# A two-layer recurrent and convolutional kernel: x copied during the recurrence into blocks of 128 lanes

### What is the reference?

```
def step(carry, xr):
    h, c = carry
    inp = jnp.concatenate([xr, h], axis=1)
    gates = lax.conv_general_dilated(inp, w_mid, (1,), 'SAME', ...) + b[None, :, None]
    i, f, g, o = jnp.split(gates, 4, axis=1)
    c2 = sigmoid(f) * c + sigmoid(i) * tanh(g)
    h2 = sigmoid(o) * tanh(c2)
    return ((h2, c2), h2)
feats = concatenate([hs_f, hs_b])              # 96 channels
y = einsum('oc,bchw->bohw', w_proj, feats)
yn = (y - mean(y)) * rsqrt(var(y) + EPS)       # over images and pixels
x1 = relu(gamma * yn + beta) + x
```

### Which lines change?

Three parts.

1. `h_rows` gets 128 lanes. `store_h` stores 64 lanes a direction instead of 48, the spare ones with their values of x. `w_proj` has zero rows for those lanes, so `h_in` and `wp` are loaded whole and their clears go.
2. A new tensor `x_parts` in DRAM holds x in 24 unbroken blocks of 128 lanes x 1536 pixels. GpSimd's queue writes it during the recurrence. First two DMAs fill the spare lanes with zeros, read from the zero lanes of `x_steps`. Then, every eight counts of `h_ready` (four steps), two DMAs copy one part's 48 lanes for each half from `x_lanes`, DRAM to DRAM. SyncE waits for all of it (`x_copied`) at the start of the residual.
3. The residual loads each part by one DMA of 128 lanes from SyncE's queue, the first two of them ahead of the mask's small loads. ScalarE issues no loads, and the clears of `x_in` go.

```diff
@@ recurrence, store_h
-                    sp.dma_start(h_rows[two, HC * d:HC * d + HC, e if d == 0 else 1 - e],
-                                 h_new[e][HI * d:HI * d + HC]).then_inc(h_stored[e], 16)
+                    own = slice(HI * d, HI * d + HI)
+                    sp.dma_start(h_rows[two, own, e if d == 0 else 1 - e], h_new[e][own]).then_inc(h_stored[e], 16)
@@ recurrence, end of the GpSimd block
+            none = x_steps[0, HC:HI]
+            zeros = bass.AP(tensor=none.tensor, offset=none.offset, ap=[[0, X_PARTS], [0, 2], [1, 16 * B * W]])
+            for half in range(2):
+                gap = x_parts[:, HI * half + C:HI * half + HI].rearrange("n (s l) x -> n s (l x)", s=2)
+                pool.dma_start(gap, zeros).then_inc(x_copied, 16)
+            for i in range(X_PARTS):
+                pool.wait_ge(h_ready, 8 * i + 1)
+                at = i % HB * PX + i // HB * X1_PART
+                for half in range(2):
+                    pool.dma_start(x_parts[i, HI * half:HI * half + C],
+                                   x_lanes[half, :, at:at + X1_PART]).then_inc(x_copied, 16)
@@ projection
-            sp.wait_ge(gaps_zero, 1)
-            for d in range(2):
-                sp.dma_start(wp[HC * d:HC * d + HC], w_proj[HI * d:HI * d + HC]).then_inc(wp_loaded, 16)
+            sp.dma_start(wp[:], w_proj).then_inc(wp_loaded, 16)
...
-                    sp.dma_start(h_in[n][0:2 * HC], h_rows[BUFS * i + n]).then_inc(h_loaded[n], 16)
+                    sp.dma_start(h_in[n][:], h_rows[BUFS * i + n]).then_inc(h_loaded[n], 16)
...
-            nc.vector.memset(wp[96:128], 0.0).then_inc(gaps_zero, 1)
-            for n in range(BUFS):
-                nc.vector.memset(h_in[n][96:128], 0.0).then_inc(gaps_zero, 1)
@@ residual
-        def load(eng, half, i):
-            n = i % BUFS
-            at = i % HB * PX + i // HB * PART
-            eng.dma_start(x_in[n][64 * half:64 * half + C], x_lanes[half, :, at:at + PART]).then_inc(x_loaded[half][n], 16)
+        def load(sp, i):
+            sp.dma_start(x_in[i % BUFS][:], x_parts[i]).then_inc(x_loaded[i % BUFS], 16)
...
+            sp.wait_ge(x_copied, 16 * (2 * PARTS + 2))
+            for i in range(2):
+                load(sp, i)
             sp.wait_ge(one_clear, 1)
...
-            for n in range(BUFS):
-                nc.vector.memset(x_in[n][:], 0.0).then_inc(x_gaps, 1)
```

More of the change, by code:

```diff
@@ L57 @@
 X1_PART = 16 * W
+X_PARTS = HB * PX // X1_PART
 CONSTS = 3 * P + HG + 2 * UNITS * UC
@@ L81, in at_least, with recurrence @@
         eng.wait_ge(sem, value)
-def recurrence(nc, x_steps, w_gates, w_kinds, h_rows):
+def recurrence(nc, x_steps, w_gates, w_kinds, h_rows, x_lanes, x_parts, x_copied):
     STEPS = H
@@ L452, in projection @@
         ps = ctx.enter_context(nc.psum_tensor("proj", [P, TURN, 512], F32))
-        wp_loaded, gaps_zero = sem("wp_loaded"), sem("gaps_zero")
+        wp_loaded = sem("wp_loaded")
         h_loaded = [sem(f"h_loaded{n}") for n in range(BUFS)]
@@ L459, in _, with body @@
         def _(sp):
-            sp.wait_ge(gaps_zero, 1)
-            for d in range(2):
-                sp.dma_start(wp[HC * d:HC * d + HC], w_proj[HI * d:HI * d + HC]).then_inc(wp_loaded, 16)
-            def body(i, first):
+            sp.dma_start(wp[:], w_proj).then_inc(wp_loaded, 16)
+            def body(i):
                 for n in range(BUFS):
-                    if first:
-                        sp.wait_ge(gaps_zero, n + 2)
                     r = TURN * i + ROWS * n
                     at_least(sp, row_summed, r - TURN + ROWS)
-                    sp.dma_start(h_in[n][0:2 * HC], h_rows[BUFS * i + n]).then_inc(h_loaded[n], 16)
-            body(0, True)
+                    sp.dma_start(h_in[n][:], h_rows[BUFS * i + n]).then_inc(h_loaded[n], 16)
+            body(0)
             with sp.Fori(1, H // TURN) as i:
-                body(i, False)
+                body(i)
         @block.tensor
         def _(pe):
-            pe.wait_ge(wp_loaded, 32)
+            pe.wait_ge(wp_loaded, 16)
             def body(i, first):
@@ L517, in _, with residual @@
             dve.wait_ge(row_measured, H)
-def residual(nc, y, stats, consts, norms, x_lanes, sums, folded, prefetch, w_mask, b_mask, mask_rows, masks_stored):
+def residual(nc, y, stats, consts, norms, x_parts, x_copied, sums, folded, prefetch, w_mask, b_mask, mask_rows, masks_stored):
     PART = X1_PART
-    PARTS = HB * PX // PART
+    PARTS = X_PARTS
     BUFS = 6
-    AHEAD = 3
     BLOCK = 512
@@ L555, in residual @@
             sem(n) for n in ("one_clear", "mask_loaded", "limit_ready", "logits_done", "masks_ready"))
-        pairing_loaded, nv_loaded, x_gaps = sem("pairing_loaded"), sem("nv_loaded"), sem("x_gaps")
-        x_loaded = [[sem(f"x2_loaded{half}{n}") for n in range(BUFS)] for half in range(2)]
+        pairing_loaded, nv_loaded, side_step = sem("pairing_loaded"), sem("nv_loaded"), sem("side_step")
+        x_loaded = [sem(f"x2_loaded{n}") for n in range(BUFS)]
         step, averaged, rooted, relued, added = (sem(n) for n in ("step", "averaged", "rooted", "relued", "added"))
         block = ctx.enter_context(nc.Block())
-        def load(eng, half, i):
-            n = i % BUFS
-            at = i % HB * PX + i // HB * PART
-            eng.dma_start(x_in[n][64 * half:64 * half + C], x_lanes[half, :, at:at + PART]).then_inc(x_loaded[half][n], 16)
+        def load(sp, i):
+            sp.dma_start(x_in[i % BUFS][:], x_parts[i]).then_inc(x_loaded[i % BUFS], 16)
         def own(i):
@@ L578, in _ @@
             sp.dma_start(limit[:, 0:1], b_mask).then_inc(mask_loaded, 16)
[L580 to L583, removed]
+            for i in range(2, PARTS):
+                if i >= BUFS:
                     sp.wait_ge(added, i - BUFS + 1)
-                load(sp, 0, i)
+                load(sp, i)
             prefetch(sp)
@@ L611, in _ @@
         def _(act):
-            for i in range(AHEAD):
-                act.wait_ge(x_gaps, i + 1)
-                load(act, 1, i)
             act.wait_ge(step, 6)
@@ L618, in _ @@
             for i in range(PARTS):
[L619 to L624, removed]
                 at = own(i)
@@ L648, in _ @@
             then(nc.vector.tensor_copy(half_stat[:], ps[:]))
-            nc.vector.tensor_copy(nv[:, 3, 7:8], half_stat[:, 0:1]).then_inc(x_gaps, 1)
-            dve.wait_ge(x_gaps, BUFS + 1)
+            nc.vector.tensor_copy(nv[:, 3, 7:8], half_stat[:, 0:1]).then_inc(side_step, 1)
+            dve.wait_ge(side_step, 1)
             nc.vector.tensor_scalar(ratio[:, 0:1], half_stat[:, 0:1], half_stat[:, 0:1], -1.0, ALU.mult,
-                                    ALU.mult).then_inc(x_gaps, 1)
-            dve.wait_ge(x_gaps, BUFS + 2)
+                                    ALU.mult).then_inc(side_step, 1)
+            dve.wait_ge(side_step, 2)
             then(nc.vector.tensor_tensor(nv[:, 0, 7:8], ratio[:, 0:1], half_stat[:, 1:2], ALU.add))
@@ L665, in _ @@
             then(nc.vector.tensor_tensor(folded[:, 0, :], ratio[:], nv[:, 1, :], ALU.mult))
-            nc.vector.tensor_tensor(tmp[:], folded[:, 0, :], nv[:, 3, :], ALU.mult).then_inc(x_gaps, 1)
-            dve.wait_ge(x_gaps, BUFS + 3)
+            nc.vector.tensor_tensor(tmp[:], folded[:, 0, :], nv[:, 3, :], ALU.mult).then_inc(side_step, 1)
+            dve.wait_ge(side_step, 3)
             then(nc.vector.tensor_tensor(folded[:, 1, :], nv[:, 2, :], tmp[:], ALU.subtract))
@@ L672, in _ @@
                 dve.wait_ge(relued, i + 1)
-                for half in range(2):
-                    dve.wait_ge(x_loaded[half][i % BUFS], 16 * (i // BUFS) + 16)
+                dve.wait_ge(x_loaded[i % BUFS], 16 * (i // BUFS) + 16)
                 at = own(i)
@@ L1451, in build @@
 def build(nc, x_steps, x_lanes, w_gates, w_kinds, w_proj, norms, consts, w_sal, b_sal, hid, w_pw1, w_mask, b_mask, out):
-    h_rows = nc.dram_tensor("h_rows", [H // 2, 2 * HC, 2, B, W], F32).ap()
+    h_rows = nc.dram_tensor("h_rows", [H // 2, P, 2, B, W], F32).ap()
     packs = nc.dram_tensor("packs", [P, WCOLS], F32).ap()
     mask_rows = nc.dram_tensor("mask_rows", [2, HB, PX], BF16).ap()
-    recurrence(nc, x_steps, w_gates, w_kinds, h_rows)
+    x_parts = nc.dram_tensor("x_parts", [X_PARTS, P, X1_PART], F32).ap()
     with ExitStack() as ctx:
@@ L1458, in sb @@
             return ctx.enter_context(nc.sbuf_tensor(name, shape, dt))
+        x_copied = ctx.enter_context(nc.semaphore("x_copied"))
+        recurrence(nc, x_steps, w_gates, w_kinds, h_rows, x_lanes, x_parts, x_copied)
         sums = sb("sums", [P, HB])
@@ L1480, in prefetch @@
                     sp.dma_start(to[:], src).then_inc(loaded, 16)
-            residual(nc, y, stats, consts, norms, x_lanes, sums, folded, prefetch, w_mask, b_mask, mask_rows,
+            residual(nc, y, stats, consts, norms, x_parts, x_copied, sums, folded, prefetch, w_mask, b_mask, mask_rows,
                      masks_stored)
```

### What does the profiler show before the change?

The page is one execution under the profiler, slowest core; times in us unless marked ns, Lnnn a source line. Parts: engine busy times, 40 slices in busy tenths (PEclk is TensorE's granted clock), DMA queues, the critical chain, the costliest instruction groups (busy, mean ns, idle before and its releaser), DMA issues. The chain is left out here.

```text
span 1804.5 us, 43886 instructions
## 1 busy us (share of the span) xinstructions
PE 1627.1 (90%) x16562; PEld 1218.5 (68%) x16562; DVE 1397.0 (77%) x2211; ACT 1275.2 (71%) x2343; POOL 54.5 (3%) x88
## 2 busy tenths in 40 slices
PE   5999999999999999999997664457999999999996
PEld 5999999999999999999997221125333333333332
DVE  4777777777777777777776445665999999999996
ACT  4888888888888888888887342713666666666663
POOL 2000000000000000000000000000000000000000
PEclk9999999999999999999998998656999999999998
DMA  4554545454555555554543998930233333333333
GB/s 113 136 146 133 145 134 143 136 144 135 142 137 140 138 139 140 137 142 135 143 134 96 246 248 182 207 75 24 57 75 76 75 75 76 75 76 76 77 77 70
DMA packets 88539, 219.07 MB, mean 121 GB/s; under 512 B 21496, under 2 KB 27532, under 8 KB 88460
## 3 DMA queue, kind: packets, MB, share of 16 engines
q1 hardware_dynamic: 80136, 193.90, 40.1%
q0 software_dynamic: 6144, 16.52, 6.1%
q10 hardware_dynamic: 2180, 7.57, 2.1%
HBM read 98.71 MB, written 61.49 MB: 89 GB/s over the span
## 5 line engine op out<-in xcount | busy, mean ns | idle before, releaser
L264 PE MATMUL gates<-state,w_high 64*128 64x384 f32 x4608 | 505.1, 337 | 0.0
L1390 DVE SCALAR_TENSOR_TENSOR acc<-h1d,wt,acc 128x768 f32<-128x768 f32 x480 | 483.3, 1017 | 25.9 <-ACT acc L1301 12.7
L264 PEld LDWEIGHTS gates<-state,w_high 64*128 64x128 f32 x4608 | 417.3, 185 | 0.0
L1168 PE MATMUL psd<-h1p,wt 64*64 64x384 f32 x3456 | 300.9, 487 | 11.3 <-ACT h2p L1333 11.3
L264 PE MATMUL gates<-state,w_low 64*128 64x384 f32 x2304 | 268.2, 338 | 0.0
L264 PE MATMUL gates<-x_both,w_high 64*128 64x384 f32 x2304 | 237.4, 338 | 18.8 <-DVE w_low L380 18.8
L1168 PEld LDWEIGHTS psd<-h1p,wt 64*64 64x64 f32 x3456 | 126.1, 132 | 186.7 <-issue 172.6
L264 PEld LDWEIGHTS gates<-x_both,w_high 64*128 64x128 f32 x2304 | 207.6, 186 | 18.7 <-issue 18.7
L317 ACT ACTIVATE sig_f<-gates 48x384 f32<-48x384 f32 x384 | 187.0, 487 | 37.9 <-PE gates L264 33.1
L264 PEld LDWEIGHTS gates<-state,w_low 64*128 64x128 f32 x2304 | 209.2, 185 | 0.0
L411 DVE TENSOR_TENSOR h_new<-sig_o,tanh_c 128x384 f32<-128x384 f32 x192 | 107.2, 558 | 122.2 <-ACT tanh_c L335 122.2
(11 more groups left out here) (139 smaller groups left out, 1550.4 us busy)
## 6 DMA issues: line engine op xcount, KB each, us to landing
x_taps<-x_both SPq DMA_DIRECT2D x192, 195.5 KB, 3.1
x_raw<-x_steps SPq DMA_DIRECT2D x192, 192.0 KB, 3.2
h_rows<-h_new SPq DMA_DIRECT2D x192, 144.0 KB, 2.3
h_in<-h_rows SPq DMA_DIRECT2D x48, 576.0 KB, 7.7
x_last<-x_both SPq DMA_DIRECT2D x192, 98.0 KB, 2.9
out<-y SPq DMA_DIRECT2D x48, 336.0 KB, 5.3
out<-z POOLq DMA_DIRECT2D x48, 336.0 KB, 5.7
sig_o<-x_steps SPq DMA_DIRECT2D x190, 48.0 KB, 2.0
```

The lines of the kernel that those rows point to most:

```text
L264: return nc.tensor.matmul(gates[p][d][:, m, 0:NH], w[own, n, m, :], moving[own], start=start, stop=stop)
L1168: mm = nc.tensor.matmul(psd[64 * m:64 * m + 64, i, 0:NH], wt[own, to:to + 64], h1[own, dy + 4 * m:dy + 4 * m + 4, dx:dx + W], start=(tap = ...
L1390: nc.vector.scalar_tensor_tensor(a, window(h1d[d % 2], tap), par(D_UNITS[s], TAP + tap), a, ALU.mult, ALU.add).then_inc(acc_done if tap == ...
```

### What were the times without the change?

| | us |
|---|---|
| median of three runs | 1803.65 |
| the profiled execution | 1806.29 |
| its span | 1804.5 |
| recurrence, first product to last h_new | 18.8 to 985.1 |
| projection, first h_in load issued to last product | 990.0 to 1108.9 |
| residual, first load issued to last add | 1110.8 to 1187.4 |
| TensorE busy in the span | 1627.1 (90%) |
| VectorE busy | 1397.0 (77%) |
| ScalarE busy | 1275.2 (71%) |

### What was predicted before the run?

TensorE was taken to bound the recurrence, DMA loads the projection and residual. Terms -17.7 - 22.1 + 12.6 + 1.0 + 0.3 = -25.9 us from the 1803.65 median gave 1777.8, forecast 1778, range 1752 to 1808 (own range 1764 to 1794).

### Faster or slower?

Run time went down by 1.4%.

The changed kernel takes 1779.6 us (median of 4 runs, 1775.4 to 1780.5), the kernel before 1804.3 us (4 runs): a ratio of 0.986 with a 95% interval of 0.9835 to 0.9883, so 1.2 to 1.7% faster. The forecast was 1778, in a range of 1752 to 1808. The profiled execution took 1780.0 us, its span is 1778.2, against 1806.29 and 1804.5 before: 26.3 us less in the span.

A forecast was written before the change was run, and what follows sets the result against it.

The forecast's parts named there:

- projection, start and 47 loads: Projection: first h_in load 1.3 us earlier without clears, then 47 loads at 2.05 instead of 2.40 us; 17.7 us less.
- the larger last store: Handover to the projection: the last h store grows from 144 to 192 KB and lands 0 to 0.9 us later; 0.3 taken.
- residual, first load to last add: Residual: from R, SyncE's first load issue, the last add ends at R + 54.5 instead of R + 76.6; 22.1 us less.
- zero fill: Kernel start: 48 KB pieces hold the small packets, x_taps lands at 33.4 and TensorE stands 12.6 us.
- copies: Recurrence: 24 times, every fourth step, DRAM-to-DRAM copies may meet the end of x_last; 1 us taken for all.
- The period of a load: Projection and residual: time T of one 128-lane load, estimated at 2.05 us, nearest to the 362 GB/s of cst and ws.
- rival B: Kernel start: the fill does not hold small packets, no stall, 1765 us; with T = 1.93 also, 1757; chance 0.29.
- Rivals C and D: Projection and residual loads: C, 2.40 us as before, 1802 or 1790, chance 0.14; D, 3.17 us, 1856 or 1843, chance 0.12.
- Wrong: Signs against the forecast: period 2.4 or 3.2 us, TensorE waiting every fourth step, or residual adds every 1.68 us.
- Rival E: Recurrence: each copy holds x_last by its whole 2.4 us, 1.7 over the slack; 41 us, 1818; chance 0.08.
- Rival F: Start of the residual: the copies are not finished when it begins; nearly excluded, chance 0.01.

The follow-up runs named there:

- the late fill: Changed kernel with the fill's two DMAs of 48 KB pieces unchanged but issued in the middle of the recurrence: 1775.57 us, ratio 0.9825 to the kernel before.
- no copy: Changed kernel without fill and copies, the host laying x out for 128 lanes with zero lanes: 1763.74 us, ratio 0.9759 to the kernel before.
- the spread fill: Changed kernel with the fill cut into 48 DMAs of 16 rows of 6144 B, one behind each copy: 1764.47 us, ratio 0.9763 to the kernel before.

### Why was the prediction right, point by point?

The terms of the sum against the spans:

| term | forecast | measured |
|---|---|---|
| projection, start and 47 loads | -17.7 | -18.4 |
| the larger last store | +0.3 | +0.5 |
| residual, first load to last add | -22.1 | -23.3 |
| zero fill | +12.6 | +15.6 |
| copies | +1.0 | 0 |
| the rest (barriers, tail) | 0 | -0.7 |
| sum | -25.9 | -26.3 |

That the sum is off by only 0.4 us is in part luck: the fill took 3.0 us more than forecast, and the other terms together came out 3.4 us lower.

**The period of a load** was the term that decided, and it held: 2.05 forecast, 2.04 measured. The half microsecond of the earlier trace rows was the right row to take. The estimate was lucky in one respect: the steady period is 1.88 us (418 GB/s), below the 1.93 of rival B, and the longer ones between bring the mean to 2.04. What makes those was not tried. The first product to the end of the last takes 97.3 us instead of 114.3, 16.95 less; from the last `h_new`'s end to the first product it is 8.6 instead of 9.6 us, with half a microsecond lost in it. The projection's first instruction comes 3.7 us after that `h_new` and not 3.2, as the store of 192 KB lands later (2.7 us in the page's issues, 2.3 in the earlier trace rows).

**Rivals C and D** had a load of 2.40 us (328 GB/s) and of 3.17 us (248 GB/s). Both are excluded by the 2.04 us and the 387 GB/s of the projection. C's mechanism, that the busiest lanes set the time and were as many before, would give 96, 112 and 128 lanes one time; they took 2.36, 2.69 and 2.04 us. The runs show the four times and no more; why 128 lanes are fast stays open. The layout theory takes 8 rows a DMA engine as the good case and 6, 7 or half of the lanes as the bad ones, but no view shows which engine carries which lanes. The Trainium skill, SBUF — State Buffer (Door 1: the DMA port swizzle), gives eight lanes to each of 16 ports and says that the rate depends on the ports reached. The two halves fit that, 3.54 us against 2.04. The order of 96, 112 and 128 lanes does not follow from it alone: by its map the fullest port gets eight rows in all three. It would need, besides, that DMA engines which meet on one port hold each other up; that is my guess, and no view shows a port.

One row was read too strongly. The prediction took 154 GB/s as the rate of two 48-lane halves. That stretch is early in the residual; later in the same stage the halves moved more (from:to, us, granted clock, DMA share, GB/s, kernel before):

```profile
1140.00:1160.00 20.00, 0.67 1.02 216
1160.00:1175.00 15.00, 0.73 1.02 238
```

So over most of the residual the halves ran nearer to the projection's 248 than to 154. What held the first parts so low was not tried.

**The residual** came 1.2 us better: first add at R + 9.1 (9.5), the wait for the mask's loads 1.14 us (under 1), and a steady load of 1.88 us, which with the buffers filled ahead of the first add made VectorE the bound for twelve adds. "Wrong" would have been adds at 1.68 throughout; they are so for half of the part.

**The fill** is where a step failed, though the mechanism was right. The end of the fill was forecast at 31.9; the second DMA was issued near 13.5 and landed 18.5 us later, at 32.0. The price of a piece holds too. From 12 to 36 us the profile counts 96 packets over 8 KB, so a piece is one packet, and GpSimd's queue has 55.0% of 16 engines' 24 us: 2.2 us a piece, as forecast.

```profile
DMA packets 1181, 6.30 MB, mean 262 GB/s; under 512 B 576, under 2 KB 576, under 8 KB 1085
q0 software_dynamic: 160, 4.72, 55.0%
```

The large pieces did hold the small packets, as the Trainium skill, DMA: Bandwidth & Descriptors (Queues, rings and completion order), has it: an engine takes turns between queues at packet boundaries. The traces agree, by up to 18.6 us to landing for 0.2 KB beside large pieces and up to 7.2 beside small ones. But the prediction asked only who waits at 20.8, `x_taps`, and took the first product as given at 18.8. At 14.5 loads were in flight that it did not list: those of `kinds`, issued until 14.4, on which `w_low` and with it the first product depend. So all of the start moved: the 4.8 us from `w_part` (32.49) to the first `x_taps` product (37.33), which I had counted as done beside the fill, came after it. Both the first product and that one are 16.5 us late. 0.9 came back: TensorE's slow first products (0.87 us for four instead of 0.52) lasted 4.1 us and not 6.3. That is not the change's doing: with the first product at 18.8 they lasted about 4 us in two of the kernels above (the late fill, no copy) and over 6 in the spread fill. The term was 12.6 and measured 15.6. Rival B, no stall at all, is excluded by the same rows.

**The copies** were forecast at 1.0 and cost nothing. `x_last` lands as in the kernel before, least, median and most from 60 to 960 us:

```profile
DMA to landing us min/median/max: 2.7/2.9/3.1
```

Rival E had them late by the whole 2.4 us of a copy. The likely reason is the one in the forecast, that a copy starts only as `x_last` lands. One of them in the trace:

```profile
204.94 1.24 SPq L201 DMA_DIRECT2D x_last<-x_both  x2
...
207.20 1.03 POOL L452 DMA_DIRECT2D x_parts<-x_lanes  x2 [38.92 <-DVE h_new L413]
```

The second half of `x_last` goes out near 205.6 and lands, by the median of 2.9 us, at 208.5, when the copy has barely been issued. No run moved the copies against it. Rival F is excluded: the last copy was issued at 966.7, and SyncE did not wait for `x_copied` before its first `x_in` load at 1109.26.

### What carries over to other kernels?

Where loads set the pace, try one DMA of all 128 lanes, even if a quarter of the bytes is padding: here 128 lanes took 2.04 us where 96 took 2.36, 112 took 2.69 and two halves 3.54. Before a bulk transfer is put beside a latency-bound loop, cut it into rows of the loop's own size and spread it, and list every small load that is in flight when it starts, the constants too. Where the host lays out an input anyway, padding there (1763.7 us) saves the copies and the fill.

### What did the runs show of the hardware that was not expected?

A DMA of 0.2 KB took up to 18.6 us to land beside 4.72 MB of 48 KB pieces from another queue, against at most 2.7 us in the kernel before; with the same bytes in 6 KB rows it was up to 7.2 us. Sixteen lanes more made a load slower (2.36 to 2.69 us), sixteen more again faster than either (2.04). And 88 DMAs of 6 KB rows, DRAM to DRAM, beside 860 us of a recurrence that already used half of the DMA engines' time, cost it nothing that the trace shows: TensorE was busy for 860.00 us of them.
